# Attention with heads of 8: the value products of two key tiles issued as one group

**Profiler page.** One profiled execution on the slowest core, in us unless ns is written; L12 is line 12 of the kernel. 1 busy time (PEld: TensorE's weight loads), 2 busy tenths in 40 slices (PEclk: granted clock), 3 DMA queues, 4 the chain that ended last, 5 costly groups with the idle time before them and its releaser, 6 DMA issues. The chain is left out here.

```text
span 973.5 us, 16042 instructions
## 1 busy us (share of the span) xinstructions
PE 827.1 (85%) x6050; PEld 484.9 (50%) x6056; DVE 554.4 (57%) x1283; ACT 426.3 (44%) x650; POOL 207.3 (21%) x268
## 2 busy tenths in 40 slices
PE   5897994857986799968898999998697996798898
PEld 2452442333654366543355466665343674243576
DVE  4695875754784578546323767673384224584412
ACT  4352783432553165425422544442365432377342
POOL 6300000000760099600000165654000400000000
PEclk9998996878999899999999999999998998999899
DMA  5750004023000000005005000000240310600000
GB/s 161 189 99 1 1 1 163 1 79 137 1 2 0 1 2 2 2 1 132 1 1 209 1 2 1 2 1 1 84 94 2 60 41 0 242 2 1 1 1 11
DMA packets 10524, 42.20 MB, mean 43 GB/s; under 512 B 2128, under 2 KB 6160, under 8 KB 9104
## 3 DMA queue, kind: packets, MB, share of 16 engines
q1 hardware_dynamic: 10144, 39.99, 13.8%
q10 hardware_dynamic: 304, 1.18, 0.4%
HBM read 36.97 MB, written 4.19 MB: 42 GB/s over the span
## 5 line engine op out<-in xcount | busy, mean ns | idle before, releaser
L295 PE MATMUL ps<-arena 32*128 32x256 f32 (+4 forms) x1472 | 243.2, 395 | 5.6 <-PEq L105 3.2
L295 PEld LDWEIGHTS ps<-arena 32*128 32x128 f32 (+2 forms) x1472 | 155.6, 159 | 52.5 <-DVE negmax L704 18.7
L704 DVE TENSOR_REDUCE negmax<-ps 128x1 f32<-128x512 f32 (+1 forms) x192 | 124.5, 685 | 37.9 <-PE ps L295 36.0
L987 DVE TENSOR_REDUCE row_max<-ps 128x1 f32<-128x512 f32 (+1 forms) x160 | 105.4, 686 | 48.7 <-PE ps L295 48.1
L295 PE MATMUL ps<-onesb 128*128 128x512 bf16 x226 | 78.4, 461 | 56.6 <-PEq L105 50.6
L969 ACT ACTIVATE probs<-ps 128x512 f32<-128x512 f32 x140 | 79.7, 597 | 97.9 <-PE ps L295 97.8
L687 ACT ACTIVATE probs<-ps 128x1024 f32<-128x1024 f32 x96 | 97.5, 1019 | 39.0 <-PE ps L295 38.4
L295 PE MATMUL ps<-xnT,weights_odd 128*128 128x512 f32 x160 | 73.7, 593 | 2.5 <-PEq L105 1.7
L1718 ACT ACTIVATE probs<-ps,weights_odd 128x512 f32<-128x512 f32 x64 | 44.0, 687 | 58.7 <-PE ps L295 58.6
L295 PEld LDWEIGHTS ps<-onesb 128*128 128x128 bf16 x226 | 22.2, 110 | 93.2 <-issue 72.3
L1003 DVE RECIPROCAL out_sb<-out_sb 128x256 f32<-128x256 f32 x32 | 55.9, 1746 | 21.8 <-ACT out_sb L975 21.8
(11 more groups left out here) (269 smaller groups left out, 1211.6 us busy)
## 6 DMA issues: line engine op xcount, KB each, us to landing
weights_odd<-in_w_L1f SPq DMA_DIRECT2D x1, 5120.0 KB, 15.4
weights_odd<-in_w_L2f SPq DMA_DIRECT2D x1, 4954.0 KB, 14.8
weights_odd<-in_w_L3f SPq DMA_DIRECT2D x1, 4180.0 KB, 13.9
weights_even<-in_w_L1x SPq DMA_DIRECT2D x1, 3594.0 KB, 12.2
arena<-q_scratch SPq DMA_DIRECT2D x24, 96.0 KB
arena<-context_q_scratch SPq DMA_DIRECT2D x24, 96.0 KB
context_k_scratch<-yT SPq DMA_DIRECT2D x4, 384.0 KB, 3.6
weights_even<-in_w_L2x SPq DMA_DIRECT2D x1, 1056.0 KB, 8.1
```

The source lines that it names most:

```text
L295: return nc.tensor.matmul(out, lhsT, rhs, start=start, stop=stop, skip_group_check=skip)
L704: nc.vector.tensor_reduce(negmax[:, chunk % 2, t, j:j + per_bank], ps[:, n % 2, :].rearrange("p (a k) -> p a k", k=Lk), AX, MAX, negate=Tr ...
L987: nc.vector.tensor_reduce(into, scores, AX, MAX, negate=True).then_inc(*reduced.up())
```

**Timings so far.**

| | before |
|---|---|
| time, median of 3 | 975.92 us (975.85 to 976.67) |
| the profiled execution's own time | 975.28 us, span 973.5 us |
| PE busy | 827.1 us (85%) |
| VectorE (DVE) busy | 554.4 us (57%) |
| ScalarE (ACT) busy | 426.3 us (44%) |
| value products, L645 | 61.4 us busy, x768 |
| exponentials, L687 | 97.5 us busy, x96, 1019 ns each |
| row maxima, L704 | 124.5 us busy, x192, 685 ns each |

**Task.**

```python
# L3_xattn; L0_xattn (causal, and over the context) and L2_ffn do the same with heads of 8
qh = (q @ Wq + bq).reshape(B, LQ, HEADS, D_K).transpose(0, 2, 1, 3)      # D_K = 8, HEADS = 16
kh = (k @ Wk + bk).reshape(B, LKV, HEADS, D_K).transpose(0, 2, 1, 3)
vh = (v @ Wv + bv).reshape(B, LKV, HEADS, D_K).transpose(0, 2, 1, 3)
scores = jnp.einsum('bhqd,bhkd->bhqk', qh, kh) * scale
attn = jax.nn.softmax(scores, axis=-1)
out = jnp.einsum('bhqk,bhkd->bhqd', attn, vh)
...
```

**Modification.** The values of a tile are no longer multiplied in the U event behind it. At every second U event TensorE multiplies those of two tiles, one after the other. The ring of probabilities grows from three tiles to four, and the exponential of tile n waits for the values of tile n-4 instead of n-3. The two banks of scores by query, the two pairs of banks of scores by key and all other events stay.

```diff
-        probs3 = probs[:, 0:3072].rearrange("p (n q) -> p n q", n=3)
+        probs4 = probs[:, 0:4096].rearrange("p (n q) -> p n q", n=4)
...
-                                                    probs3[:, u % 3, half(j)], start=kt == 0, stop=kt == nkt - 1,
+                                                    probs4[:, u % 4, half(j)], start=kt == 0, stop=kt == nkt - 1,
...
                         elif kind == "U":
                             if n < last_unit:
                                 U_scores(n)
-                            if n >= 1:
+                            if n >= 2 and n % 2 == 0:
+                                U_values(n - 2)
                                 U_values(n - 1)
...
-                            if n >= 3:
-                                act.wait_ge(probs_used.sem, probs_used.at(n - 2))
+                            if n >= 4:
+                                act.wait_ge(probs_used.sem, probs_used.at(n - 3))
                             i = 2 + 2 * (n % 2)
-                            nc.scalar.activation(probs3[:, n % 3, :], ps[:, i:i + 2, :].rearrange("p a q -> p (a q)"),
+                            nc.scalar.activation(probs4[:, n % 4, :], ps[:, i:i + 2, :].rearrange("p a q -> p (a q)"),
                                                  ACT.Exp, scale=scale).then_inc(*probs_ready.up())
```

**Estimate beforehand.** TensorE was taken to bound the context attention's loop, made uneven by waiting for VectorE's second maximum. Terms 2 + 1.2 + 1.6, with 0.4 for longer last groups, were written as about +4: 979.5 us, range 973 to 984.

**After the run.** Run time stayed within half a per cent, up by 0.49%.

The changed kernel takes 978.94 us (median of 7 runs, 977.50 to 982.07), the kernel before 975.35 (971.90 to 976.67): a ratio of 1.0049, interval 1.0029 to 1.0068. It is slower by about 3.6 us (0.5%).

A forecast was written before the change was run, and what follows sets the result against it.

The forecast's parts named there:

- What is saved: Context attention, TensorE: sixteen value products take about 1.01 us against 2 x 0.58 plus 0.1, saving 0.25 per pair.
- What is given back: Context attention: fourth bank of scores awaits the second maximum, 1.75 us from a value group's end; chunk 7.0 to 7.1.
- The turns of shift and sums: Context attention, TensorE: these turns fall into the gap before the fourth bank, so they add nothing to the chunk.
- The self-attentions: Sublayers 0 and 2, own keys: about +0.1 us in each of 16 chunks, 1.6 in all; VectorE or ScalarE weigh more.
- The sum: Whole kernel: 2 + 1.2 + 1.6, with the 0.4 longer last group in some stages, written as about +4 us.
- the longer last group: End of some stages: the last value group takes 0.4 us longer.
- The strongest other side: Context attention: turns absorb the maxima's wait, half of the 12 us saving comes through, 970 us; chance of faster 0.2.

**Why the prediction was right in its main step, and where it missed.**

The forecast was slower, to 979.5 us (973 to 984); measured were 978.94 against 975.35. The main cause: the wider value group makes TensorE's work uneven, and with only two banks for the scores by query it then stands waiting for VectorE's second maximum, 0.37 and 0.39 us in each chunk of four tiles, which went from 6.77 to 7.06. That is the loss of the two attentions over the context, 2.8 of the 4.87 us by which the four attentions grew. Most of the rest, 1.65 us, lies in the self-attention of sublayer 2 and comes from another wait, for ScalarE's copy of the shift, which the forecast did not have.

1. *What is saved.* It was forecast that sixteen value products in one group take about 1.01 us until the next product, against twice 0.58 plus an entry of 0.1, a saving of 0.25 us per pair of tiles. The changed kernel's sixteen take 1.00, and with all maxima cut to half of their keys, so that nobody waits for VectorE, pairing shortens a chunk of four tiles from 6.75 to 6.29 us: 0.23 per pair. In the trace, full-width products of 256 columns begin 0.11 us apart, but the first narrow one begins 0.20 behind the last of them (872.90 and 873.10). The type is not the reason: the turn of the sums, fp32 too but of full width, begins 0.11 behind such a product (871.34 and 871.45). The Trainium skill, in "TensorEngine Tiling (Array Packing)", Key Properties, says that a change of tiling mode drains TensorE. By that rule each group saved spares a drain, and the 0.09 us at the entry agree with it.

2. *What is given back.* It was forecast that from the end of a value group the fourth bank of scores must await 0.42 us until VectorE starts, two maxima and a signal, 1.75 in all, and that a chunk against the context would then take 7.0 to 7.1 us instead of 6.77. In sublayer 3 it took 7.06. TensorE stands twice per chunk, 0.37 and 0.39 us, and saves 0.46 to 0.5: +0.26 to +0.3, measured +0.29. Shown by taking the cause away: with half maxima on both kernels the sign turns, from +0.29 to -0.46 us per chunk, and the paired kernel is the faster one, 959.67 against 967.16 us, whereas the unpaired chunk did not move (6.77 to 6.75). The steps are as forecast too: from the end of a long group to the start of the fourth bank 1.77 us (870.57 to 872.34), then 0.76 to the next group and 1.00 for it, 3.53 for half a chunk. A value group in every step had filled the time in which VectorE makes its maxima.

3. *The turns of shift and sums.* They were put into the gap and not added. The trace shows that: with the turn of the sums in the gap the fourth bank starts 1.77 us behind the end of the long group, with the turn of the shift in it 1.78 (874.10 to 875.88), and 1.75 was forecast without either.

4. *The self-attentions were mis-sized.* About +0.1 us in each of their 16 chunks was put down, with no more reason than that VectorE and ScalarE weigh more there. Sublayer 2 had +0.33 in a steady chunk (3.67 to 4.00) and +1.65 in all; in sublayer 0 a steady chunk stayed at 5.56 and the sum was +0.46. The step that failed is in sublayer 2. The turn of the sums must wait until ScalarE has copied the shift out of bank 7, which both turns share, 1.46 us from the turn of the shift, 1.00 of them the copy. Before, TensorE had 1.54 us of work in that stretch, a value group among it; the change moved that group into the other stretch of the chunk, which grew by 0.40, while this one could shrink by no more than 0.08. TensorE stands there for 0.59 us. With the copy cut to half, 0.57 us, a chunk took 3.57, and with half maxima it stayed at 4.00: the wait is for the copy and not for VectorE. Sublayer 2's excess and sublayer 0's shortfall partly cancelled: +2.1 against the 1.6 forecast.

5. *The sum.* Forecast were +2.0 for sublayer 3, +1.2 for sublayer 0's context part and +1.6 for the rest. These add up to 4.8, and the longer last group (0.4 in some stages) was to come on top, but the forecast wrote about +4 and gave a time 3.6 above the kernel before. Between the first and the last turn of the sums +1.57, +1.19 and +2.11 were measured, 4.87 in all, so the terms were better than the total written under them. That the forecast met the medians' difference, 3.6 us, so closely is luck: it is the slip in the sum, and runs of one kernel lie 4 to 5 us apart. In sublayer 3 the steady chunks had their +0.29 and the last interval, with its longer group at the end, +0.44 (4.23 to 4.67), but the chunks at the end, where no scores by query are left to make, gave 0.37 back (5.61 to 5.24): there, without maxima to await, the saving shows.

6. *The strongest other side*, that the turns absorb the wait and 970 us result, did not come about, since the turn of the sums takes TensorE 0.30 us where VectorE's maxima leave it 0.67 us (0.30 and the wait of 0.37). The ring of four tiles has no part in the loss: alone it gave 0.9990 (0.9969 to 1.0010) times the kernel before.

What was not shown is a good order. Making the scores by key of every second tile ahead of the scores by query was thought to fill the gap; it cost 13 us without the pairing (988.78) and left 984.53 with it. A third bank for the scores by query, which would be expected to remove the wait without leaving out work, was not tried: all eight banks are in use. So that two banks are too few is read from the wait and from the code, and not from a run with three.

**What to carry to other kernels.**

A group of small products that TensorE's bound loop makes in every step may be just what hides another engine's latency. Before merging two of them, lay out the longest stretch without the group and the longest with it, and compare the first with what the two buffers allow the other engine (here 1.75 us from the end of a group) and not only the mean loads: VectorE was 85% busy in these chunks (17.25 of 20.31 us) and yet became the wait. If buffers are short, merging needs a faster consumer first, as the runs with half maxima show, or, which no run here tried, a third buffer. And do the same for every other latency that the group had covered where it stood: in sublayer 2 that was a 1.00 us copy for which TensorE had hardly waited.

**What the runs showed of the hardware.**

ScalarE's copy of the shift, 1,024 columns on only 8 partitions, takes 1.00 us, about as long as the exponential of 1,024 columns on 128 partitions (1.02), and 0.57 for 512 columns: in these rows the time goes by the columns and not by the partitions. Going over to products 32 columns wide costs TensorE 0.09 us at the entry, 0.20 between starts instead of 0.11. And a TensorE that stands for 0.37 us can show as idle for 0.2, because the products before it are counted busy to their modelled end; a stall is read from starts, not from the idle column.
